# Tags of the first two experts' slots: products with zero-one matrices in place of a reload

## What was changed

The reload leaves out experts 0 and 1 (`TAGGED`). Their tags of the last batch are computed. After the down product of expert 0, each of the four token tiles of `routed` (its first 32 columns, tags foremost) is multiplied with `spot(e)` into 32 partitions of a PSUM bank, for two experts: eight products. ScalarE copies the bank to `oT`, and four products with `tag_sum` (a matrix of ones and zeros) add the four tiles and turn slots into partitions. VectorE's `join_tags` adds this to the tags that the early load brought and takes off the mark of an empty slot. `slot_targets(0)` and both `weigh` calls move ahead in VectorE's order, and expert 3 becomes the first of the four loads left.

```diff
-    TARGETS = ((0, 1), (1, 3), (3, 4), (4, 6), (6, NE))
-    TARGET_LOADS = (0, 2, 1, 3, 4)
+    TAGGED = 2
+    TARGETS = ((0, TAGGED), (2, 3), (3, 4), (4, 6), (6, NE))
+    TARGET_LOADS = (2, 1, 3, 4)
...
+        TAG_BANK, TAG_OUT = MISC_BANK, 2
...  (ScalarE)
-            for e in range(SPOTS - 1):
-                silu(e)
-                take_y(e)
+            silu(0)
+            take_y(0)
+            act.wait_ge(tag_mm, 1)
+            nc.scalar.activation(oT[:, :], ps[:, TAG_BANK, :], ACT.Copy).then_inc(tag_ok, 1)
+            silu(1)
+            take_y(1)
...  (VectorE)
             moments1(0)
+            nc.vector.tensor_reduce(out=tag_sum[:, :], in_=ident[:, :].rearrange("p (t c) -> p c t", c=32)[:, 0:TAG, :],
+                                    axis=AX.X, op=ALU.add).then_inc(sums_ok, 1)
...
+            def join_tags():
+
+                cs = slice(0, TAGGED * CC)
+                dve.wait_ge(tag_mm, 2)
+                link(nc.vector.tensor_tensor(xs[:, cs, 0:TAG], ps[:, TAG_OUT, 0:TAGGED * CC * TAG].rearrange("p (k c) -> p k c", c=TAG),
+                                        xs[:, cs, 0:TAG], ALU.add))
+                link(nc.vector.tensor_scalar(tag_over[:, :], xs[:, cs, TOKEN], float(NOWHERE) + 0.5, -float(NOWHERE),
+                                        ALU.is_ge, ALU.mult))
+                link(nc.vector.tensor_tensor(xs[:, cs, TOKEN], xs[:, cs, TOKEN], tag_over[:, :], ALU.add))
...  (slot_targets)
-                dve.wait_ge(s_xs[i], 16)
+                if i == 0:
+                    join_tags()
+                else:
+                    dve.wait_ge(s_xs[i], 16)
...
             hidden(1)
+            slot_targets(0)
             fill(2)
+            weigh(0)
+            weigh(1)
             hidden(2)
-            slot_targets(0)
-            weigh(0)
             slot_targets(1)
-            weigh(1)
             slot_targets(2)
...  (TensorE)
             down(0)
+            pe.wait_ge(w2_ok, B + 1)
+            pe.wait_ge(token_ok, B - 1)
+            for e in range(TAGGED):
+                for t in range(TB):
+                    last = mm(ps[32 * t:32 * t + 32, TAG_BANK, e * CAP:(e + 1) * CAP], routed[:, (B - 1) % 2, t, 0:32],
+                              spot(e)[:, t, :], start=True, stop=True)
+            last.then_inc(tag_mm, 1)
             rises(1)
+            pe.wait_ge(tag_ok, 1)
+            for k in range(TAGGED * CC):
+                last = mm(ps[:, TAG_OUT, k * TAG:(k + 1) * TAG], oT[:, k * P:(k + 1) * P], tag_sum[:, :], start=True, stop=True)
+            last.then_inc(tag_mm, 1)
             slots(2)
             down(1)
```

More of the change, by code:

```diff
@@ L177, in adaln_moe_program @@
         code = sb("code", [P, TB, NE])
+        tag_sum = sb("tag_sum", [P, TAG])
+        tag_over = sb("tag_over", [P, TAGGED * CC])
         place_no = sb("place_no", [P, CAP])
@@ L249, in adaln_moe_program @@
         s_scat = [sem(f"s_scat{i}") for i in range(2)]
-        s_xs = [sem(f"s_xs{i}") for i in range(len(TARGETS))]
+        s_xs = [None] + [sem(f"s_xs{i}") for i in range(1, len(TARGETS))]
         s_early = sem("s_early")
         early_t, early_ok, code_ok, spot_ok, y_ok = (sem(n) for n in ("early_t", "early_ok", "code_ok", "spot_ok", "y_ok"))
+        tag_mm, tag_ok = sem("tag_mm"), sem("tag_ok")
         s_back = sem("s_back")
@@ L1487, in variances @@
                 if b == 0:
-                    pe.wait_ge(sums_ok, 2)
+                    pe.wait_ge(sums_ok, 3)
                 elif b == 1:
```

## The program it belongs to

```python
router_logits = x_flat @ router_w.T + router_b
top_vals, top_ids = jax.lax.top_k(router_logits, TOP_K)
top_probs = jax.nn.softmax(top_vals, axis=-1)
...
for e in range(N_EXPERTS):
    tok, slot = jnp.nonzero(top_ids == e, size=CAPACITY, fill_value=(N, 0))
    w = probs_pad[tok, slot][:, None]
    xin = x_pad[tok]
    a = xin @ W[e]
    b = xin @ V[e]
    y = a * (b * jax.nn.sigmoid(b)) @ W_out[e]
    out = out.at[tok].add(y * w)
return out[:N].reshape(Bq, Tq, D)
```

## Baseline

| what | us |
|---|---|
| time, median of 3 (lowest, highest) | 290.97 (290.10, 291.04) |
| the profiled execution's own time; its span | 291.87; 290.1 |
| last scatter into `slot_rows` starts; lands | 245.04; 249.43 |
| reload issued (SyncE) | 249.45 |
| scatters into `choice_rows`: first, eleventh and sixteenth start | 253.47, 266.54, 272.95 |
| the sixteenth lands; loads of `choice_rows` issued | 275.20; 275.22 |

### Profiler output for the unedited kernel

The page is one execution under the profiler, slowest core; times in us unless marked ns, Lnnn a source line. Parts: engine busy times, 40 slices in busy tenths (PEclk is TensorE's granted clock), DMA queues, the critical chain, the costliest instruction groups (busy, mean ns, idle before and its releaser), DMA issues.

```text
span 290.1 us, 6001 instructions
## 1 busy us (share of the span) xinstructions
PE 247.3 (85%) x2080; PEld 111.9 (39%) x2080; DVE 226.1 (78%) x480; ACT 186.2 (64%) x354; POOL 138.3 (48%) x202
## 2 busy tenths in 40 slices
PE   7988889999999999999999999999998679599000
PEld 6453333222323333333323433333336568588000
DVE  4986899999999998999899999999423584355055
ACT  2567528898887797888789779879883332244000
POOL 7138799992039132176014057205057857077500
PEclk9999999999999999999999999999999999999655
DMA  7466843234550332555206156200000200411184
GB/s 202 98 188 171 214 140 111 63 114 149 172 154 20 117 117 78 198 149 171 63 11 196 53 166 177 69 3 1 3 4 18 63 9 8 137 59 51 43 309 125
DMA packets 26812, 30.43 MB, mean 105 GB/s; under 512 B 5077, under 2 KB 20243, under 8 KB 26656
## 3 DMA queue, kind: packets, MB, share of 16 engines
q1 hardware_dynamic: 22880, 26.01, 30.0%
q0 software_dynamic: 1536, 2.05, 2.3%
q10 hardware_dynamic: 2368, 2.02, 2.2%
HBM read 16.57 MB, written 14.52 MB: 107 GB/s over the span
## 4 chain that ended last, share of the span: by engine, by line
PE 44%; DVE 24%; issue 10%; DMA 8%; ACT 6%; POOL 5%; SPq 1%; POOLq 1%; DVEq 0%; ACTq 0%
PE ps L1578 14%; DVE neg_max L1035 13%; PE ps L1564 11%; PE ps L1549 6%; POOL slot_rows L658 3%; PE ps L1768 3%; ACT probs L844 3%; DMA slot_rows<-routed,dest 2%; DMA qk<-choice_rows 1%; DMA x_sb<-in_L_attn_x 1%; DMA k_op<-k_stack 1%; PE ps L1618 1%; PE ps L1780 1%; PE ps L1591 1%; PE ps L1605 1%
## 5 line engine op out<-in xcount | busy, mean ns | idle before, releaser
L1035 DVE TENSOR_REDUCE neg_max<-ps 128x2 f32<-128x1024 f32 x128 | 151.3, 1218 | 6.8 <-PE ps L1549 5.8
L844 ACT ACTIVATE probs<-ps 128x512 f32<-128x512 f32 x232 | 126.3, 595 | 25.4 <-PE ps L1564 23.2
L1564 PE MATMUL ps<-q_op,k_op 56*128 56x512 bf16 x256 | 84.9, 384 | 1.2 <-ACT probs L844 0.9
L1578 PE MATMUL ps<-probs,v_op 128*32 128x256 f32 x1024 | 81.6, 391 | 2.9 <-ACT oT L777 1.5
L1549 PE MATMUL ps<-k_op,q_op 54*128 54x512 bf16 x256 | 70.3, 382 | 0.8
L1564 PEld LDWEIGHTS ps<-q_op,k_op 56*128 56x128 bf16 x256 | 21.0, 93 | 61.5 <-ACT probs L844 43.5
L658 POOL DMA_INDIRECT slot_rows<-routed,dest x32 | 33.3, 1042 | 13.7 <-issue 10.4
L1578 PEld LDWEIGHTS ps<-probs,v_op 128*32 128x32 f32 x1024 | 20.4, 108 | 39.3 <-issue 34.9
L595 POOL TENSOR_TENSOR rstd<-var_eps,root 128x4 f32<-128x4 f32 (+1 forms) x5 | 4.6, 916 | 37.6 <-DVE var_eps L1091 37.5
L690 POOL DMA_INDIRECT choice_rows<-qk_rest,back x16 | 15.9, 991 | 12.0 <-DVE qk_rest L1391 8.4
L1505 PE MATMUL ps<-ident 128*128 128x128 f32 x119 | 17.3, 294 | 2.1 <-POOL ident L498 1.6
(11 more groups left out here) (193 smaller groups left out, 310.3 us busy)
## 6 DMA issues: line engine op xcount, KB each, us to landing
q_op<-q_stack SPq DMA_DIRECT2D x32, 108.0 KB
k_op<-k_stack SPq DMA_DIRECT2D x32, 108.0 KB
choice_rows<-sq SPq DMA_DIRECT2D x4, 512.0 KB
q_stack<-qk_part SPq DMA_DIRECT2D x4, 384.0 KB, 2.6
k_stack<-qk_part SPq DMA_DIRECT2D x4, 384.0 KB, 2.7
slot_rows<-xn SPq DMA_DIRECT2D x2, 528.0 KB, 5.0
x_sb<-in_L_attn_x SPq DMA_DIRECT2D x4, 256.0 KB, 4.6
q_stack<-qk_part SPq DMA_DIRECT2D x4, 256.0 KB, 3.0
```

The source lines that it names most:

```text
L844: nc.scalar.activation(probs[:, t % 2, h, :], ps[:, key_bank(n)[0], :], ACT.Exp).then_inc(exp_ok, 1)
L1035: nc.vector.tensor_reduce(out=neg_max[:, n // PT % 2, n % PT:QT:PT], in_=ps[:, bank:bank + 2, :], axis=AX.X, op=ALU.max, negate=True).then ...
L1564: mm(ps[:, bank, :], k_op[rows, g, h, t * P:(t + 1) * P], q_op[rows, g, h, :], start=True, stop=True).then_inc(key_mm, 1)
L1578: last = mm(ps[32 * h:32 * h + 32, PV_BANK, cols], v_op[:, g, t, h, :], probs[:, t % 2, h, cols], start=(t == 0 and u % 2 == 0 and piece = ...
```

## Forecast, written ahead of the run

GpSimd's sixteen scatters of results were taken to set the end, gaining only what TensorE's chain moves: 0.1 us, give or take 0.4. Forecast 290.7 us, between 289.7 and 291.7; within 0.3% had 0.58.

## Timing with the edit

Run time went up by 0.51%.

The kernel became slower: 292.26 us (median of 20) against 290.64 us (median of 20), ratio 1.0051, 95% interval 1.0037 to 1.0066. The profiled execution of after took 292.11 us with a span of 290.3 us. Against the profiled execution of before, 291.87 us, that is only 0.24 us more, while the medians differ by 1.62 us. So the two traces put side by side do not show the loss; the profiled execution of before was itself 1.2 us above its kernel's median.

What follows compares the result with a forecast made beforehand.

Steps and rivals of the forecast that it cites:

- the idle time: TensorE, after rises of expert 2, idles 2.93 us for the reload (249.27 to 252.20); the added products fit inside it.
- GpSimd catching up: Scatters of results: the first four begin about 3.3 us earlier, but the eleventh starts at 266.57 us, against 266.54 before.
- The products' cost: TensorE's chain: sixteen overlapping passes take 1.3 us, eight passes of four small products about 0.9 us.
- The rival by which they would not overlap: TensorE's sixteen passes cost 3.4 us instead of 1.3, overrunning the slack: about 292.8 us; slower in all had 0.18.
- The new wait for the hidden product: Down product of expert 2 waits for the hidden product, 0.69 us after the rises, starting near 252.3 us against 252.4.
- the sum: TensorE's chain, with the products inside its wait for the reload, gains 0.1 us, give or take 0.4.

## Looking back

### Why the prediction was wrong

The main cause: the twelve products lengthen TensorE's chain of experts by 2.09 us, and GpSimd's scatters of results, which set the end, wait for that chain. The idle time that was to hide the products is usually shorter than the 2.93 us counted on: with all of it taken away the old kernel's median fell by 0.5 us only. With the products (and ScalarE's copy between them) alone added to the old kernel the time rose to 292.65 us, ratio 1.0054 (1.0029 to 1.0078). With everything of the change but the products it was 290.58 us, ratio 1.0002 (0.9978 to 1.0027). The change as a whole is 1.0051 (1.0037 to 1.0066).

**The step that failed: the idle time.** The prediction let TensorE idle 2.93 us for the reload and put the products inside it. That was true of one execution. Repeated profiles of the unchanged kernel had waits of 2.50, 1.06 and 0 us. The last scatter before the reload took 3.85, 4.15 and 2.16 us there from its start to the issue of the reload. In the last two it was also issued 1.2 us sooner, and TensorE came 0.40 and 1.86 us later, since its clock had fallen. With the wait taken away altogether (two scatters less ahead of the reload) the old kernel fell from 290.75 to 290.25 us only (by the interval between no gain and 1.7 us).

How long the usual wait is can be estimated. Without a wait the down product of expert 2 starts 1.00 us after the transposes of expert 3, as it waits for the hidden product (249.87 against 248.87 us with two scatters less). Behind the wait of 2.93 us it started 0.25 us after them, at 252.45 against 252.20:

```profile
252.45 1.06 PE L1780 MATMUL ps<-qk_part,xn 128*128 128x128 f32 x8
```

So the first 0.75 us of a wait cost nothing, and 0.5 us of time stand for a usual wait of some 1.25 us (2.5 at the far end of the interval), an estimate that holds if the two scatters change nothing else. The execution that waited 1.06 us took 290.70 us, about the median, and only 9 of 51 timed executions of the old kernel took 291.87 us or longer, as the one did that the prediction was read from.

The warning stood in the profile: its execution took 291.87 us, above the highest of the three times known then (291.04 us), and this answer for the scatters into `slot_rows` and their reloads, of the kernel before, has the wait's own source as the longest of its kind:

```profile
DMA to landing us min/median/max: 2.0/2.4/4.4
```

The Trainium skill, "DMA: Bandwidth & Descriptors", section "Anatomy of one DMA — SWDGE (gpsimd) path", gives such a DMA about 2.0 us plus its bytes at 436 GB/s; for 128 rows of 528 bytes that is an estimate of 2.16 us, and of 2.0 us for the less than 0.01 MB that this scatter's packets carried. Four of the eight profiles agree to within 0.2 us, with 2.12 to 2.16 us from the scatter's start to the reload's issue; the other four had 3.85 to 4.41, where the measurement decides.

In these four, and in none of the others, a transfer of 16 KB on a queue that the profile names instruction, 0.9 us long, came in between: 30 of the scatter's 32 packets went ahead of it or just as it began, and two only as it ended. This is the DMA of the first profile of the unchanged kernel, 246.4 to 248.4 us, in 40 slices of 0.05 us (q0 carries the scatter):

```profile
GB/s 0 0 0 0 14 14 25 1 0 0 0 0 0 0 0 0 0 0 0 0 328 0 0 0 0 0 0 0 0 0 0 0 0 0 0 0 0 0 1 0
...
q8 instruction: 1, 0.02, 2.9%
q0 software_dynamic: 32, 0.00, 1.6%
```

The 30 packets stand at 246.6 to 246.8 us, the start of the transfer at 247.4, the two late packets at 248.3; the scatter landed at 249.43. In the other four profiles this transfer began at another time (242.8 with the products alone, 242.9 with the change, 244.7 with two scatters less, 249.3 in the repeat of the unchanged kernel that had no wait), and the 32 packets went together. That the transfer held the two packets up is read from this order of events; no run moved it by itself.

**GpSimd catching up: right.** The prediction said that four scatters freed early gain only what TensorE's chain gains. It put the eleventh scatter at 266.57 us; it started at 266.69, behind expert 5's weighing at 265.43 + 0.42 = 265.85. That execution had entered the stretch 0.34 us later than the one of before; without this it is 266.35. Without the products, GpSimd started 4.9 us sooner and still gained nothing that could be measured (ratio 1.0002), as it waited for TensorE.

**The products' cost: right.** Forecast 1.3 + 0.9 = 2.2 us, found 2.09. The sixteen passes overlap: 1.07 us, where eight passes of equal width in the rises take 1.89. The Trainium skill, "TensorE: Matmul & The Clock Gate", section "Part 3: Packing small matmuls — row/col tiling", says that small products can run at the same time in separate tiles of the array, the tile's column being given by the 32 partitions that the output goes to. This agrees with it. The rival by which they would not overlap did not happen; that its 292.8 us came near the measured 292.26 is chance.

**The new wait for the hidden product: right.** The down product of expert 2 was forecast near 252.3 us; it started at 252.54, or 252.20 without the 0.34 us of its later entry. Of these, 0.24 us are a later load of `x` (VectorE's first statistics at 4.73 against 4.49), and about 0.09 the new reduction that builds `tag_sum`.

So the sum held against the one execution that it was read from (292.11 against 291.87 us), and missed the median by 1.6 us, since the time forecast was set against the median, 290.97, and the slack taken from an execution 0.9 us above it. Besides, 290.97 less the 0.1 us that the sum gives is 290.87, and the prediction says 290.7; it names nothing for the rest.

Still open: why the transfer on the instruction queue comes at 246 to 247.4 us in three executions of the unchanged kernel and at 249.3 in the fourth, whether the products are what moved it to 242.9 us, and how the waits are spread over the executions that were not profiled. That the usual wait is worth little is shown by the median with no wait at all; the four waits are single executions.

### What to carry to other kernels

Slack read from one trace is the slack of one execution. Before work is put into it, hold the execution's own time against the median, and the wait's source (here a DMA landing of 4.4 us, where 2.4 was the middle) against others of its kind in the same trace. Work that fills a wait which comes and goes is paid in full by the executions without it, and a wait lifted on one engine is worth only as much as the next chain, here TensorE's, lets through.

### What the runs showed of the hardware

- The landing of the last indirect scatter before a reload fell into two groups over eight profiles: 2.12 to 2.16 us from start to the reload's issue in four, 3.85 to 4.41 us in four. In the four long ones, two of its 32 packets went only at the end of a 16 KB transfer of 0.9 us on an instruction queue; in the others that transfer came at another time.
- GpSimd's indirect scatters mostly took 0.97 us each, but 1.30 to 1.92 us in all thirteen cases in which one began while VectorE wrote a zero-one matrix of 128x1024 (1.22 us). Each of these ended 0.83 to 0.86 us after the write did. In the repeat of the unchanged kernel that waited 1.06 us one began just ahead of that write and took 0.98, and the last scatter was issued 1.2 us sooner. First the kernel before as first profiled, then that repeat:

```profile
238.38 1.21 DVE L1194 TENSOR_TENSOR q_op<-place_no,code 128x1024 f32<-128x1024 f32 x1
238.70 1.74 POOL L658 DMA_INDIRECT slot_rows<-routed,dest  x1 [0.30 <-issue]
...
238.73 0.98 POOL L658 DMA_INDIRECT slot_rows<-routed,dest  x1 [0.30 <-issue]
238.78 1.22 DVE L1194 TENSOR_TENSOR q_op<-place_no,code 128x1024 f32<-128x1024 f32 x1
```

- In four of the eight profiles TensorE's granted clock fell between 230 and 239 us. In the worst, of the unchanged kernel, it was 0.89 in the stretch 230 to 233 us and 0.50, which is 1.2 of 2.4 GHz, from 233 to 239; the first profile of the same kernel, with the same products ahead, stayed at 1.00. The first products of the last stage then took 3.06 us in place of 1.89.
